# Reordering the hand-over from attention to the expert layer in a fused Trainium2 kernel

### What does this kernel compute?

```python
# attention, on xh = layernorm(x), k = v = ctx
D = exp(log_D - max(log_D))                  # causal, from the forget and input gates
C = (q @ k.T / sqrt(dh)) * D
h = (C / (max(abs(sum(C)), exp(-max_log_D)) + 1e-6)) @ v
h = (h - mean(h)) / sqrt(var(h) + 1e-5)      # per head
x = x + h * norm_w
# experts, on xt = layernorm(x)
probs = softmax(xt @ router_w.T); gate = top4(probs)
shared = gelu(xt @ shared_up.T) @ shared_down.T
routed = (gelu(xt @ routed_up.T) * gate) @ routed_down.T
x = x + shared + routed
```

### What does the change do?

It permutes work of the same instructions. On TensorE the heads of the last unit go first in slot 16, then the logits of pair 1 (before, at the end of slot 15), then the transposes, and only then the up product of chunk 0 (before, ahead of the heads). On VectorE the differences of pair 1 move from between the normalizers and the centring of batch 6 to slot 16, behind the variance of batch 6; the first routing step of pair 1 moves behind the normalizers of batch 7. On ScalarE the squares of batch 6 come ahead of the exponential of pair 1. On GpSimd batch 6 is finished between the powers of batches 6 and 7 (slot 16, before 18). Pair 2's LayerNorm: statistics and power one slot earlier, normalization, transposes and logits one slot later. Pair 3: statistics, power and shift one slot earlier; its normalization stays at slots 23 and 24. The finish of the last batch on VectorE goes from slot 21 to slot 20, behind the shift of pair 2. The gates of pair 1 are transposed and taken in slot 19, not 18.

```diff
--- before.py
+++ after.py
@@ -314,13 +314,13 @@
 
 
         CLOSING = None
-        STATS2, RSTD2, SHIFT2, NORM2 = [8, 12, 19, 21], [8, 12, 19, 22], [9, 13, 20, 23], [10, 14, 20, 23]
-        TURN_X2, TAKE_X2, LOGITS, DIFFS = [10, 14, 22, 25], [10, 15, 22, 25], [11, 15, 23, 26], [12, CLOSING, 24, 27]
+        STATS2, RSTD2, SHIFT2, NORM2 = [8, 12, 18, 20], [8, 12, 18, 21], [9, 13, 20, 22], [10, 14, 21, 23]
+        TURN_X2, TAKE_X2, LOGITS, DIFFS = [10, 14, 23, 25], [10, 15, 23, 25], [11, CLOSING, 24, 26], [12, CLOSING, 25, 27]
         REXP, ROUTE_A, ROUTE_B, ROUTE_C = (
             [11, CLOSING, 27, 27], [12, CLOSING, 27, 27], [12, 17, 27, 28], [CLOSING, 17, 27, 28])
-        TURN_GATE, TAKE_GATE = [13, 18, 29, 31], [13, 18, 29, 31]
-        HEAD_RSTD, FINISH = {16: 6, 17: 7}, {18: 6}
-        LAST_FINISH = 21
+        TURN_GATE, TAKE_GATE = [13, 19, 29, 31], [13, 19, 29, 31]
+        HEAD_RSTD, FINISH = {16: 6, 17: 7}, {16: 6}
+        LAST_FINISH = 20
         DOWN_FIRST = (28, 29, 30)
 
         TAKE_Y = [UNITS + CHUNKS * (g + 1) + LAG - 1 for g in range(PAIRS)]
@@ -756,8 +756,8 @@
                 if v == UNITS:
 
                     take_heads(v - 1)
+                    square_heads(LAST - 1)
                     router_exp(1)
-                    square_heads(LAST - 1)
                     nc.scalar.preload_act_table(ACT.Gelu)
                 if v == UNITS - 1:
                     take_x2(1)
@@ -1103,8 +1103,6 @@
                     turn_heads(v - 2)
                 if r == 1 and i + 1 < PAIRS:
                     gates(i + 1)
-                if v == UNITS:
-                    up(0)
                 if 1 <= v <= UNITS:
                     heads(v - 1)
                 if 1 <= v and v + 1 < UNITS:
@@ -1115,8 +1113,10 @@
                 if v < UNITS:
                     router_products(v)
                 if n == 0:
+                    logits(1)
                     turn_heads(UNITS - 2)
                     turn_heads(UNITS - 1)
+                    up(0)
                     up(1)
                     up(2)
                 if n >= LAG and v in DOWN_FIRST:
@@ -1404,9 +1404,10 @@
                 if v == DIFFS[0]:
                     router_differences(0)
                 if v == UNITS:
+                    head_variance(LAST - 1)
+                    router_differences(1)
+                    normalizers(LAST)
                     route_a(1)
-                    head_variance(LAST - 1)
-                    normalizers(LAST)
                     centre_heads(LAST)
                 if 1 <= v < UNITS:
                     weigh(v)
@@ -1418,13 +1419,13 @@
                     weigh_experts(n)
                 if n == 1:
                     head_variance(LAST)
-                if v == LAST_FINISH:
-                    last_finish()
                 if r == 2 and i + 2 < PAIRS:
                     first_shift(i + 2)
                 for j in range(LATE, PAIRS):
                     if v == SHIFT2[j]:
                         second_shift(j)
+                if v == LAST_FINISH:
+                    last_finish()
                 for j in range(PAIRS):
                     if v == DIFFS[j] and j:
                         router_differences(j)
@@ -1436,8 +1437,6 @@
                     head_variance((v - 4) // 2)
                 if v % 2 == 1 and 3 <= v < UNITS:
                     normalizers((v - 3) // 2)
-                    if v == UNITS - 1:
-                        router_differences(1)
                     centre_heads((v - 3) // 2)
                 for j in range(LATE):
                     if v == SHIFT2[j]:
```

### What did one profiled run look like?

How to read it: one execution, slowest core, us unless ns; L and a number is a source line. 1 busy time by engine, 2 the same in 40 slices (tenths; PEclk the granted TensorE clock), 3 DMA queues, 4 the chain that set the end, 5 groups by cost and what they waited for, 6 DMA issues and landing times.

```text
span 164.8 us, 3424 instructions
## 1 busy us (share of the span) xinstructions
PE 145.3 (88%) x1125; PEld 103.3 (63%) x1125; DVE 111.7 (68%) x334; ACT 106.7 (65%) x224; POOL 99.2 (60%) x102
## 2 busy tenths in 40 slices
PE   6679699899989899999988968499998999999991
PEld 2244577677757677777756635275754788887830
DVE  2568378988899989798997596285267444553701
ACT  3264728485767678796558373365998887777801
POOL 8707522222651909649798489526875798987900
PEclk9999999999999999999999999969999999999999
DMA  4978990000000000000008930893000695799202
GB/s 153 287 197 276 288 245 2 0 6 0 4 0 0 0 4 4 0 2 4 0 10 209 228 78 8 204 229 78 0 0 12 166 227 125 158 233 249 68 0 64
DMA packets 13233, 15.73 MB, mean 95 GB/s; under 512 B 1488, under 2 KB 7648, under 8 KB 13216
## 3 DMA queue, kind: packets, MB, share of 16 engines
q1 hardware_dynamic: 12976, 14.95, 36.8%
q10 hardware_dynamic: 240, 0.57, 1.1%
HBM read 14.33 MB, written 1.18 MB: 94 GB/s over the span
## 4 chain that ended last, share of the span: by engine, by line
PE 47%; DVE 17%; ACT 12%; issue 9%; POOL 8%; DMA 3%; ACTq 1%; DVEq 0%; POOLq 0%
PE pQK L903 5%; POOL hrstd L494 4%; DMA spread<-consts 3%; ACT x2hat L664 3%; PE pE L880 2%; PE pT L1042 2%; PE pH L935 2%; PE pE L1011 2%; ACT sel L720 2%; DVE Mrow L1170 2%; PE pE L1012 2%; PE pE L1013 2%; PE pT L1044 2%; PE pH L938 2%; PE pT L1043 2%
## 5 line engine op out<-in xcount | busy, mean ns | idle before, releaser
L464 POOL TENSOR_SCALAR_AFFINE_SELECT D<-D 128x1024 f32<-128x1024 f32 x16 | 18.1, 1132 | 29.7 <-ACT D L633 29.7
L1212 DVE TENSOR_TENSOR C<-pQK,D 128x1024 f32<-128x1024 f32 x16 | 19.4, 1214 | 6.6 <-POOL D L464 3.8
L903 PE MATMUL pQK<-qT,keys 32*128 32x128 f32 x256 | 18.6, 282 | 2.6 <-DVE C L1212 1.9
L633 ACT ACTIVATE D<-pE 128x1024 f32<-128x1024 f32 x16 | 16.3, 1017 | 6.8 <-PE pE L884 6.7
L903 PEld LDWEIGHTS pQK<-qT,keys 32*128 32x128 f32 x256 | 15.7, 186 | 6.2 <-issue 6.2
L720 ACT ACTIVATE sel<-spares 128x512 fp32r<-128x512 f32 x27 | 16.8, 624 | 3.4 <-PE pH L1044 1.4
L1357 DVE TENSOR_TENSOR spares<-pQK,laid 128x512 f32<-128x512 f32 x12 | 8.2, 685 | 9.6 <-ACT pQK L710 9.6
L521 POOL TENSOR_TENSOR Mst<-spares,sel 128x512 fp32r<-128x512 f32 x9 | 11.7, 1297 | 4.9 <-ACT sel L720 4.9
L880 PE MATMUL pE<-sel,Gst 128*128 128x256 f32 x64 | 11.8, 306 | 2.1 <-DVE Gst L1174 1.6
L521 POOL TENSOR_TENSOR sel<-spares,sel 128x512 fp32r<-128x512 f32 x9 | 11.6, 1292 | 2.5 <-ACT sel L720 2.4
L521 POOL TENSOR_TENSOR Gst<-spares,sel 128x512 fp32r<-128x512 f32 x9 | 11.7, 1297 | 0.9 <-ACT sel L720 0.7
(11 more groups left out here) (201 smaller groups left out, 381.3 us busy)
## 6 DMA issues: line engine op xcount, KB each, us to landing
laid<-gate_rows_hbm SPq DMA_DIRECT2D x12, 256.0 KB, 6.4
keys<-gate_rows_hbm SPq DMA_DIRECT2D x8, 256.0 KB, 5.5
x_sb<-x SPq DMA_DIRECT2D x4, 256.0 KB, 4.9
ctxT<-ctx_cols SPq DMA_DIRECT2D x4, 256.0 KB, 4.9
ctx_sb<-ctx_rows SPq DMA_DIRECT2D x4, 256.0 KB, 5.4
keys<-ctx_cols SPq DMA_DIRECT2D x32, 32.0 KB, 3.7
ctxT<-gate_rows_hbm SPq DMA_DIRECT2D x4, 256.0 KB, 4.5
D<-gate_rows_hbm SPq DMA_DIRECT2D x4, 256.0 KB, 4.5
```

The lines of the kernel that those rows point to most:

```text
L464: nc.gpsimd.affine_select(out=d, in_=d, pattern=[[0, UHEADS * TILES], [1, P]], compare_op=ALU.is_ge, fill=0.0, base=0, channel_multiplier= ...
L633: nc.scalar.activation(D[:, u % 2, :, :, :].rearrange("p h k s -> p (h k s)"), pE[:, :, :, :].rearrange("p h k s -> p (h k s)"), ACT.Exp). ...
L903: last = nc.tensor.matmul(pQK[:, 2 * group + e, k, :], keys[rows, e, a + k * P:a + (k + 1) * P], qT[rows, i % 2, t:t + P], start=True, sto ...
L1212: nc.vector.tensor_tensor(C[:, u % 2, :, :, :].rearrange(flat), pQK[:, :, :, :].rearrange(flat), D[:, u % 2, :, :, :].rearrange(flat), ALU ...
```

### How fast was the old version?

| | |
|---|---|
| median of 3 launches | 166.65 us (166.48 to 166.69) |
| profiled execution: time, span | 166.49 us, 164.8 us |
| busy: TensorE, VectorE, ScalarE, GpSimd | 145.3, 111.7, 106.7, 99.2 us |
| chain that ended last, by engine | PE 47%, DVE 17%, ACT 12%, issue 9%, POOL 8%, DMA 3% |

### What happened to the run time?

The kernel now needs 2.3% less time.

The changed kernel takes 162.7 us (median; 162.48 to 163.07), against 166.67 beside it: a ratio of 0.9768, 95% interval 0.974 to 0.9797, so 2.3% faster. The span of the profiled execution fell from 164.8 to 160.7 us.

The account below looks back on a forecast made before the run. The expert pipeline's start, held by one chain through the powers and pair 2's shift, was taken as decisive. Gelu of chunk 7 3.3 us earlier, less 0.2 for new waits: 166.65 - 3.1 = 163.5 us, range 162.3 to 165.2.

Parts of the forecast that it names:

- What bounds the stage: From 130 us TensorE is full, GpSimd nearly so; the expert pipeline's start after the attention counts, later stages only shift.
- Earlier first power: GpSimd's power of batch 6: last heads, up product and logits 1.7 us earlier, so it starts about 93.8 instead of 95.45.
- Finish between the powers: GpSimd: finish of batch 6 ends at 98.9, five us earlier; second power almost unmoved, pair 2's shift about 1.8 us earlier.
- Freeing the gelu of chunk 5: ScalarE: this gelu no longer stands behind pair 2's shift; with the earlier shift, ScalarE's wait falls from 3.80 to about 1.2 us.
- Pair 3's work ahead of the weighting of chunk 5: VectorE, given back: shift, last finish and pair 3's statistics (about 2.7 us) go first; weighting of chunk 5 ends near 106.9.
- new waits: A subtraction of 0.2 us from the 3.3 us gained at the gelu of chunk 7, leaving 3.1.
- The clock dip: TensorE ran at a granted clock of 0.68 between 105 and 110 us; this dip should shrink, no size given.
- The feared other side: Batch 6's variance no earlier: finish delays second power 2.2 us, VectorE's queue holds chunk 5 until about 109; slower 0.08.

### Why was the prediction right, and what it sized wrongly?

**Main cause.** The 4.0 us were idle time of the engines between about 90 and 114 us; the chain through pair 2's and pair 3's LayerNorms had held back the gelu of chunk 8, which moved from 114.21 to 110.19 us. Behind it the kernel took 50.6 us before and 50.5 after. The larger part, 2.74 us, lies between the start of pair 2's normalization and that gelu (8.76 to 6.02 us; called the stretch below). It comes from untangling two queues: before, the gelu of chunk 5 stood on ScalarE behind pair 2's normalization, its weighting stood on VectorE ahead of the last finish (the finish of batch 7) and pair 3's statistics, and so pair 3's shift came late. Before, the gelu of chunk 5, its weighting, the start of the last finish, and pair 3's shift:

```profile
106.23 0.57 ACT L710 ACTIVATE pQK<-pH 128x512 f32<-128x512 f32 x1
106.84 0.69 DVE L1357 TENSOR_TENSOR spares<-pQK,laid 128x512 f32<-128x512 f32 x1 [1.43 <-ACT pQK L710]
107.45 0.42 DVE L1337 TENSOR_TENSOR h<-hc,hrstd 128x256 f32<-128x256 f32 x1
...
111.68 1.19 DVE L1282 SCALAR_TENSOR_TENSOR shift<-mv,rstd 128x4 f32<-128x4 f32 x1
```

After, the gelu of chunk 5 is early, and the last finish goes ahead of its weighting (the last row, with that of chunk 6); pair 3's shift starts at 108.25:

```profile
101.87 0.58 ACT L710 ACTIVATE pQK<-pH 128x512 f32<-128x512 f32 x1 [0.70 <-DVE spares L1357]
...
104.06 0.42 DVE L1337 TENSOR_TENSOR h<-hc,hrstd 128x256 f32<-128x256 f32 x1
...
106.70 1.25 DVE L1357 TENSOR_TENSOR spares<-pQK,laid 128x512 f32<-128x512 f32 x2
```

With the last finish and pair 3's statistics, power and shift (together called pair 3's work) put back behind that weighting, the normalization put back ahead of that gelu, and nothing else undone, the stretch was 8.76 us again and the kernel took 165.5 us (0.9925 of before, 0.9888 to 0.9962). The other 1.28 us are an earlier start of pair 2's normalization.

**What bounds the stage: right.** The forecast took the start of the expert pipeline as decisive and the rest as merely moved. In eight of eleven profiled launches the distance from the gelu of chunk 8 to the end was 50.5 to 50.6 us. The other three (51.5, 51.5 and 52.6 us) are those with pair 3's work early and pair 2's normalization in its old slot, where TensorE fell behind.

**Earlier first power: right in size, incomplete in mechanism.** The forecast had ScalarE's wait for the last heads set it, put the heads 1.7 us earlier and the power at 93.8 us. The heads came 2.1 us earlier, the power 1.45, at 94.00: in the changed kernel ScalarE had the heads at 91.89 and then stood 0.86 us for the centring of batch 6, a step the forecast did not name.

```profile
91.17 1.27 POOL L510 TENSOR_TENSOR x2lo<-x2T,x2hi 128x512 fp32r<-128x512 f32 x1
...
91.67 1.05 DVE L1252 SCALAR_TENSOR_TENSOR hc<-hsum,h 128x256 f32<-128x256 f32 x1
...
92.76 0.42 ACT L644 ACTIVATE hsq<-hc 128x256 f32<-128x256 f32 x1 [0.86 <-DVE hc L1252]
```

The centring started 1.29 us earlier than before (92.96), as pair 1's differences no longer stand ahead of it, but it took 1.05 us instead of 0.42 beside a GpSimd subtraction. So an estimated 0.6 us of the early start was lost again. The new order on TensorE, VectorE and ScalarE at the hand-over, alone, gave nothing measurable (ratio 0.9994, 0.9952 to 1.0037): GpSimd then idled 0.91 us for the variance of batch 7. Everything but it gave 164.1 us, so with the rest in place it is worth 1.3 to 1.4 us. What each engine's part in it is worth was not separated.

**Finish between the powers: right direction, small value.** Pair 2's shift was forecast 1.8 us earlier, near 103.5; it started at 103.98, 1.27 us earlier than 105.25. Putting the finish back behind both powers cost 0.62 us at the normalization in the trace, and 163.6 us against 162.7 in time, with intervals that overlap (0.9754 to 0.9921 of before, and 0.974 to 0.9797), so the 0.62 us is the firmer figure. It shortens nothing; it fills the gap that the early first power opens. The finish itself ended 4.6 us earlier, and that number by itself was worth nothing.

**Freeing the gelu of chunk 5: right that it matters.** The forecast had this gelu no longer stand behind pair 2's normalization. With the normalization alone put back in its old slot, ahead of it, the kernel took 163.8 us, by the ratios about 0.7 us more (0.9808 against 0.9768, with intervals that overlap). The stretch itself was then as short (5.69 us); 0.9 us was lost behind it, but in a launch of 166.46 us, so the size is not firm. With pair 3's work undone, undoing the slot as well lengthens the stretch by 1.50 us (7.26 to 8.76) and the time from 164.8 to 165.5 us (0.9881 and 0.9925 of before, with intervals that overlap).

**Pair 3's work ahead of the weighting of chunk 5: booked on the wrong side.** The forecast listed it as a cost, and stopped at the gelu of chunk 7: 3.3 us earlier, measured 2.98, less 0.2 for new waits. The weighting did hold up that gelu by 1.12 us. But the term that came out too small is what follows: pair 3's shift started at 108.25 instead of 111.68, so ScalarE's wait of 1.86 us ahead of pair 3's normalization vanished, and the lead grew by 1.04 us more, to 4.02. The sum was 3.1 us, the measured change 4.0.

That the figure at chunk 7 came so close is in part luck. Before, its gelu came 4.98 us after the start of pair 2's normalization, with TensorE's granted clock at 0.50 (1.2 GHz) from 107 to 110 us. With pair 3's work and the slot undone, and a clock of 1.00, it came 3.89 us after it. In both, the gelu of chunk 8 came 8.76 us after it, as ScalarE's wait for pair 3's shift took the difference up (1.86 us and 2.96 us). So about 1.1 of the 2.98 us at chunk 7 goes with the clock dip of before, and had not held up chunk 8; the wait that ends last here is that for the shift.

**A part of the gain hangs on the timing of one short operation.** Before, pair 3's shift took 1.19 us instead of 0.16, beside a GpSimd subtraction that had started 0.10 us ahead of it. It was stretched in all three profiled kernels with pair 3's work and the slot as before (1.19, 1.24 and 1.24 us), and the forecast did not name it. With pair 3's work alone put back, the kernel took 165.2 and 164.8 us in two runs. In the profile of one, the shift took 1.22 us, and 1.06 of the 1.24 us lost in the stretch (7.26 against 6.02) are this one operation; in the other it took 0.16 us, and the stretch was 6.69.

**The parts do not add.** Pair 3's work moved alone, on the kernel before, shortened the stretch to 5.7 or 6.2 us, but its times were 0.994 (0.9884 to 0.9996) and, in a second run in which three of four launches took about 169 us, 1.0101 (1.0021 to 1.0182) of before. In the second run's trace TensorE had waited 2.21 us for the gelu of chunk 5, and from 108 to 112 us its granted clock was 0.57. Why those launches differ so much among themselves stays open.

**The clock dip: it shrank, as forecast, and gave nothing here.** In the changed kernel the clock was 1.00 from 104 to 112 us, against 0.85 (104 to 108) and 0.73 (108 to 112) before. But it was also 1.00 there with only the hand-over order changed and with pair 3's work and the slot undone, and the stretch was 8.77 and 8.76 us, with 50.5 us behind it (before, 8.76 and 50.6).

**The feared other side** (if the variance of batch 6 comes no earlier, the finish delays the second power by 2.2 us, time 167.6) did not come: the second power ended 0.95 us later than before, as the first had started 1.45 us earlier.

### What carries over to other kernels?

When queues of several engines are executed in order, follow a wait round the loop: an operation that waits on one engine can hold another's queue, whose next entry feeds the first. Carry a sum on to the last wait of the stage, not to the first milestone that looks good, and test whether the distance from there to the end is constant. Moving work within a serial chain gained here only idle time that it filled.

### What did the runs show of the hardware?

A VectorE operation of 128x4 elements (the shift, with its inputs in SBUF) took 0.16 us alone and 1.19, 1.22 or 1.24 us when a GpSimd subtraction of 128x512 had begun 0.06 to 0.10 us before it; it ended within 0.02 us of the GpSimd operation (before: at 112.87, the subtraction at 112.85). The centring of batch 6 in the changed kernel, with both its inputs in SBUF, took 1.05 us beside such a subtraction, ending 0.28 us behind it, and 0.42 us before, without one. VectorE operations reading PSUM beside GpSimd were not stretched (0.42 us for the scaling of the heads, whose first input is in PSUM). The Trainium skill, SBUF — State Buffer, section "SBUF: two separate sides", says that VectorE and GpSimd share a port pair as an exclusive lock, which an operation with two SBUF inputs needs against a GpSimd operation that reads SBUF, and that the later one blocks. The rows of the subtraction agree. Those of the powers do not: a power on GpSimd reads SBUF too, and the centring of batch 7 ran inside one without being stretched, before:

```profile
95.45 2.94 POOL L494 TENSOR_TENSOR hrstd<-hln,power 128x16 f32<-128x16 f32 x1
...
96.81 0.43 DVE L1252 SCALAR_TENSOR_TENSOR hc<-hsum,h 128x256 f32<-128x256 f32 x1
```

The same operation took 0.42 us at 96.06 in the changed kernel, inside its first power (94.00 to 96.94). So in this kernel the subtraction beside a VectorE operation cost time, and the power did not.

The power on GpSimd took 2.90 to 2.94 us for 128x16 elements and 1.03 to 1.04 for 128x4: a small operation, but two of them and a third stood in series on the path.
